# Graph layer and mixture of experts: order of x's loads, of the projections and of GpSimd's constants, and another way to the standard deviation

### What is the reference?

```python
def layer(x, adj, ...):                       # x 4096 x 128, adj 4096 x 4096, fp32
    h = layernorm(x)
    sim = tanh(adj * adj) * (adj > 0)
    new_adj = keep the 350 largest of each row of sim
    h2 = tanh(h @ W_proj + b_proj)
    x = x + relu(new_adj @ (h2 @ W_gcn) + b_gcn)
    z = layernorm(x)
    top 2 of 8 experts by z @ Wg.T + bg, softmax over the two
    return x + sum over the two of p * (relu(z @ W1[e].T + b1[e]) @ W2[e].T + b2[e])
```

### What does the change do?

SyncE issues x's piece 0, chunk 0, x's piece 1, chunk 1, x's piece 2, chunk 2 and so on. TensorE and ScalarE project one group of x ahead of the chunk that needs it, where it was two, and group n+1 is projected in the middle of chunk n's matmuls. GpSimd makes its constants once the first group of x is normalised, and the first four weight pieces are loaded after that, still after the last group of x. `norm_scale` gets mean and variance from one aggregating operation for each group of 128 rows, and the three Newton steps of the inverse square root are carried by two interleaved recurrences.

```diff
-        mean = sb("mean", [P, C])
+        moments = sb("moments", [P, C, 2])
+        mean = moments[:, :, 0]
...
         def norm_scale(eng, link, c0, n):
 
-            st, mn, vr, rs, tp = (a[:, c0:c0 + n] for a in (stats, mean, var, rstd, tmp))
-            eng.tensor_tensor(mn, st[:, :, 1], st[:, :, 4], ALU.add)
-            eng.tensor_tensor(vr, st[:, :, 2], st[:, :, 5], ALU.add)
-            link(eng.tensor_tensor(tp, st[:, :, 1], st[:, :, 4], ALU.subtract))
-            eng.tensor_scalar(mn, mn, 0.5, None, ALU.mult)
-            eng.tensor_scalar(vr, vr, 1.0 / D, EPS, ALU.mult, ALU.add)
-            link(eng.scalar_tensor_tensor(tp, tp, 0.25, tp, ALU.mult, ALU.mult))
-            link(eng.tensor_tensor(vr, vr, tp, ALU.add))
-
-            link(eng.tensor_scalar(rs.bitcast(i32), vr.bitcast(i32), -0.5, float(0x5F3759DF), ALU.mult, ALU.add))
+            for c in range(c0, c0 + n):
+                last = eng.bn_aggr(moments[:, c, :], stats[:, c, :])
+            link(last)
+            vr, rs, tp, tq = (v[:, c0:c0 + n] for v in (var, rstd, tmp, tmp2))
+            link(eng.tensor_scalar(vr, moments[:, c0:c0 + n, 1], EPS, None, ALU.add))
+            eng.tensor_scalar(rs.bitcast(i32), vr.bitcast(i32), -0.5, float(0x5F3759DF), ALU.mult, ALU.add)
             link(eng.tensor_scalar(vr, vr, -0.5, None, ALU.mult))
-            for step in range(3):
-                link(eng.tensor_tensor(tp, rs, rs, ALU.mult))
-                link(eng.tensor_tensor(tp, tp, vr, ALU.mult))
-                last = eng.scalar_tensor_tensor(rs, tp, 1.5, rs, ALU.add, ALU.mult)
-                if step < 2:
-                    link(last)
-            return last
+
+            link(eng.tensor_tensor(tp, rs, rs, ALU.mult))
+            link(eng.tensor_tensor(tp, tp, vr, ALU.mult))
+            for step in range(2):
+                eng.scalar_tensor_tensor(rs, tp, 1.5, rs, ALU.add, ALU.mult)
+                link(eng.scalar_tensor_tensor(tq, tp, 1.5, tp, ALU.add, ALU.mult))
+                link(eng.scalar_tensor_tensor(tp, tp, 1.5, tq, ALU.add, ALU.mult))
+            return eng.scalar_tensor_tensor(rs, tp, 1.5, rs, ALU.add, ALU.mult)
...
             load_x(0)
-            load_x(1)
             for n in range(NCH):
...
                 sp.dma_start(abuf[:, n % NBUF, :, :], adj_tiles[n // NK, n % NK, :, :, :]).then_inc(s_a[n % NBUF], 16)
-                if n == 0:
-                    load_x(2)
+                if n < 2:
+                    load_x(n + 1)
...
-            pool.wait_ge(s_xn1, NK)
-            for i in range(4):
-                load_weights(i)
+            pool.wait_ge(s_xn1, 1)
             pool.memset(ones_bf[:, :], 1.0)
...
-            for i in range(4, 6):
+            pool.wait_ge(s_xn1, NK)
+            for i in range(4):
                 load_weights(i)
...
-            turned_out(0)
             square_chunk(0)
+            turned_out(0)
+            tanh_chunk(0)
             projected_out(0)
-            tanh_chunk(0)
-            turned_out(1)
...
                     square_chunk(n + 1)
+                    if n == 0:
+                        turned_out(1)
                     tanh_chunk(n + 1)
-                if n == 0:
-                    projected_out(1)
-                    turned_out(2)
+                if n + 1 < NK:
+                    projected_out(n + 1)
                 if n + 2 < NK:
-                    projected_out(n + 2)
-                if n + 3 < NK:
-                    turned_out(n + 3)
+                    turned_out(n + 2)
...
             project(0)
-            turn_group(1)
...
                 for cc in range(CK):
+                    if n + 1 < NK and cc == CK // 2:
+                        project(n + 1) if n else turn_group(1)
...
                 if n == 0:
                     project(1)
-                    turn_group(2)
                 if n + 2 < NK:
-                    project(n + 2)
-                if n + 3 < NK:
-                    turn_group(n + 3)
+                    turn_group(n + 2)
```

More of the change, by code:

```diff
@@ L157, in gnn_moe_layer @@
         rowid = sb("rowid", [P, C], i32)
+        key = sb("key", [P, C])
+        tmp2 = key
         rowidf = sb("rowidf", [P, C])
         count = sb("count", [P, C])
-        key = sb("key", [P, C])
         keyrow = t_flat[0:1, 0:N]
@@ L640, in _ @@
             link(pool.tensor_scalar(is_p0[:, :], is_p1[:, :], -1.0, 1.0, ALU.mult, ALU.add))
-            for i in range(6, 8):
-                load_weights(i)
             pool.wait_ge(s_small, 112)
             link(pool.tensor_scalar(b2_f[:, :, :], b2_f[:, :, :], WS, 0.0, ALU.mult, ALU.add))
-            load_weights(8)
+            load_weights(4)
             link(pool.tensor_copy(b2_h[:, :, :], b2_f[:, :, :]))
-            load_weights(9)
+            load_weights(5)
             link(pool.tensor_tensor(b2_f[:, :, :], b2_f[:, :, :], b2_h[:, :, :], ALU.subtract))
-            load_weights(10)
+            load_weights(6)
             link(pool.tensor_scalar(b2_f[:, :, :], b2_f[:, :, :], is_p1[:, 0:1], 0.0, ALU.mult, ALU.add))
-            load_weights(11)
+            load_weights(7)
             link(pool.memset(b2_hl[:, :, :], 0.0))
@@ L695, in _ @@
             unit_column()
-            for i in range(12, 2 * NPC):
+            for i in range(NPC, 2 * NPC):
                 load_weights(i)
@@ L1216, in _ @@
             act.activation(wp_unit[0:D - 1, :], ps_cnt[0][0:D - 1, 0:D], ACT.Copy, scale=1.0 / WX).then_inc(s_wpu, 1)
+            square_chunk(0)
             turned_out(0)
-            square_chunk(0)
+            tanh_chunk(0)
             projected_out(0)
-            tanh_chunk(0)
-            turned_out(1)
             def tanh_rows(f, r):
```

### What did one profiled run look like?

How to read it: one execution, slowest core, us unless ns; L and a number is a source line. 1 busy time by engine, 2 the same in 40 slices (tenths; PEclk the granted TensorE clock), 3 DMA queues, 4 the chain that set the end, 5 groups by cost and what they waited for, 6 DMA issues and landing times.

```text
span 448.7 us, 7572 instructions
## 1 busy us (share of the span) xinstructions
PE 390.1 (87%) x2264; PEld 231.1 (51%) x2264; DVE 356.8 (80%) x946; ACT 329.7 (73%) x329; POOL 206.2 (46%) x296
## 2 busy tenths in 40 slices
PE   1899999999789889989999999999797999999500
PEld 1555434444244343435445544447595889999500
DVE  6999888783999999986788999985989767666435
ACT  2788999679879967979999889983454666666300
POOL 5049877000003600810720648854667777777700
PEclk9999999999999999999999999999898999999955
DMA  8829998866376956867875769825854555431069
GB/s 246 330 97 381 386 327 278 312 251 224 107 269 208 307 185 215 289 261 276 257 300 192 278 202 317 330 66 87 113 82 137 109 116 113 93 83 58 22 226 338
DMA packets 54259, 95.00 MB, mean 212 GB/s; under 512 B 34037, under 2 KB 41258, under 8 KB 46018
## 3 DMA queue, kind: packets, MB, share of 16 engines
q1 hardware_dynamic: 43584, 79.40, 53.8%
q0 software_dynamic: 5920, 12.78, 9.1%
q10 hardware_dynamic: 4706, 2.23, 1.7%
HBM read 77.90 MB, written 12.27 MB: 201 GB/s over the span
## 4 chain that ended last, share of the span: by engine, by line
PE 50%; DVE 27%; issue 9%; ACT 6%; DMA 5%; ACTq 1%; SPq 1%; POOL 0%; POOLq 0%; DVEq 0%
PE bank L1458 26%; PE bank L1586 6%; ACT tbuf L1198 4%; PE bank L1560 3%; PE bank L1562 3%; PE bank L1561 3%; PE bank L1587 3%; DVE marks L921 3%; DVE marks L924 3%; DMA tbuf<-expert_rows 2%; DVE rowbf L780 2%; DVE stats L745 1%; DMA abuf<-in_adj_tiles 1%; ACT tbuf L1202 1%; DVE tbuf L1105 1%
## 5 line engine op out<-in xcount | busy, mean ns | idle before, releaser
L1458 PE MATMUL bank<-tbuf,g_sb 128*128 128x512 f32 x512 | 235.0, 603 | 1.6 <-ACT tbuf L1202 1.6
L1458 PEld LDWEIGHTS bank<-tbuf,g_sb 128*128 128x128 f32 x512 | 93.4, 192 | 102.1 <-issue 99.4
L691 POOL DMA_INDIRECT routed_rows<-aug,slots x64 | 82.9, 1296 | 99.9 <-DVE base L904 82.2
L1198 ACT ACTIVATE tbuf<-abuf 128x2048 f32<-128x2048 f32 x64 | 121.5, 1898 | 8.1 <-DVE key L1082 3.5
L1202 ACT ACTIVATE tbuf<-tbuf 128x2048 f32<-128x2048 f32 x64 | 122.3, 1911 | 2.0
L705 POOL DMA_INDIRECT expert_rows<-abuf,xmeta x72 | 71.2, 988 | 26.6 <-issue 16.5
L924 DVE SCALAR_TENSOR_TENSOR marks<-abuf,marks 128x2048 bf16<-128x2048 int32 x32 | 73.1, 2285 | 0.8
L1586 PE MATMUL bank<-w2hl,tbuf 128*128 x288 | 53.9, 280 | 5.7 <-DVE tbuf L1105 5.7
L1587 PE MATMUL bank<-w2hl,tbuf 128*128 x288 | 51.9, 224 | 0.0
L1105 DVE SCALAR_TENSOR_TENSOR tbuf<-bank,tbuf 128x512 f16<-128x512 f32 x72 | 46.7, 685 | 5.7 <-ACT tbuf L1299 5.2
L1307 ACT ACTIVATE abuf<-bank,xmeta 128x128 f32<-128x128 f32 x72 | 22.9, 364 | 38.5 <-PE bank L1587 35.8
(11 more groups left out here) (247 smaller groups left out, 430.3 us busy)
## 6 DMA issues: line engine op xcount, KB each, us to landing
abuf<-in_adj_tiles SPq DMA_DIRECT2D x64, 1024.0 KB, 5.6
wstage<-in_w POOLq DMA_DIRECT2D x16, 256.0 KB, 7.2
tbuf<-expert_rows SPq DMA_DIRECT2D x8, 512.0 KB, 6.9
out<-xres ACTq DMA_DIRECT2D x8, 256.0 KB, 6.2
routed_rows<-pad SPq DMA_DIRECT2D x9, 130.0 KB, 2.6
expert_rows<-abuf,xmeta POOLq DMA_INDIRECT x72, 2.5
routed_rows<-aug,slots POOLq DMA_INDIRECT x64
abuf<-routed_rows SPq DMA_TRANSPOSE x40
```

The lines of the kernel that those rows point to most:

```text
L691: pool.indirect_dma_start(xs, bass.IndirectOffsetOnAxis(ap=slots[:, q, k * SUB + cc:k * SUB + cc + 1], axis=0), aug[:, q, k, cc, :], None) ...
L1198: act.activation(tbuf[:, n % NBUF, :, :], abuf[:, n % NBUF, :, :], ACT.Square).then_inc(s_sq, 1)
L1458: last = pe.matmul(ps_feat[ib % 2][:, :], g_sb[:, c, :], tbuf[:, buf, cc, :], start=(c == 0), stop=(c == C - 1))
```

### What were the times without the change?

| | us |
|---|---|
| time, median of 3 runs | 452.17 (451.25 to 452.74) |
| the profiled execution | 450.45 |
| its span | 448.7 |
| PE busy | 390.1 (87%) |
| DVE busy | 356.8 (80%) |
| ACT busy | 329.7 (73%) |
| POOL busy | 206.2 (46%) |

### Did it help?

The edit cost 2.1% of the run time.

The changed kernel took 460.47 us (median of 10 runs), the kernel before 451.25 us beside it: a ratio of 1.0214, 95% interval 1.0181 to 1.0246, so 9.2 us slower. The profiled execution took 460.24 us, its span is 458.5 us against 448.7.

What follows compares the result with a forecast made beforehand. It took VectorE to bound the first 30 us, normalising all of x before the mark that lets chunk 4 in. 452.2 + 3.2 (start losses) - 1.5 (later gain) = 453.9 us, range 450.8 to 456.3.

Steps and rivals of the forecast that it cites:

- its constants are not on the path: GpSimd's constants at the start: moved earlier, they may free or disturb VectorE by some tenths of a us.
- What bounds the start: First 30 us: VectorE normalises all of x before its first mark frees chunk 4's buffer; earlier chunks 0 to 3 gain nothing.
- The last piece of x behind chunk 1: Start of VectorE's work: 1.2 us new waiting plus about 0.4 us for 20 aggregations; first mark and chunk 4 1.6 us later.
- The projections' new order: Behind chunk 4: leftover projections and turns, and a copy of about 0.6 us before each chunk's features, cost 1.6 us more.
- The gain in `norm_scale`: VectorE's path, three blocks between 110 and 195 us: each series about 0.5 us shorter, -1.5 us in all.

### Why was the prediction right in direction and wrong in size?

Forecast were 453.9 us (450.8 to 456.3) and a slower kernel. It is slower, but at 460.5 us.

- **The main cause of the measured outcome, missed.** Of GpSimd the prediction said that its constants are not on the path, worth some tenths. It looked at the constants and not at the loads that moved with them in GpSimd's queue. The weight piece that TensorE needs first went from an issue at 49.4 us to one at 66.8 us, behind the building of the gate bias, and landed at 72.1 us; TensorE, done with everything else at 68.6 us, waited 3.6 us and ran the next two groups wholly or partly at half clock (2.05 against 1.13 us, 4.08 against 3.60 us). With only these issues moved forward again the kernel took 455.1 us instead of 460.5; with GpSimd's part of the change alone, the kernel before went from 451.9 to 464.1 us. This is the step that failed. The building itself took 11.6 us where it had taken 7.6; what lay beside it is shown in the last section. The constants, too, were put too low: in that kernel with GpSimd's part alone VectorE's first mark and chunk 4 came 1.8 us later, about 1.5 of them beside the constants.
- **What bounds the start: right.** The first mark of VectorE, behind all of x, lets chunk 4 in. Chunks 0 to 3 were squared 2.9 to 4.4 us sooner and the gain ended in the wait for chunk 4, 6.24 us long where it had been 0.56.
- **The last piece of x behind chunk 1: near in size, partly by luck.** Forecast was a mark 1.6 us later, 1.2 us of it for waiting and 0.4 for the aggregating steps; it came 1.9 us later. With the loads' order alone it came 1.2 us later. From the start of the last piece's statistics to the mark it is 12.75 us in the full change and 12.47 before, so the new steps cost 0.3 us, and 20 aggregations took 1.43 us, 0.07 each where 0.08 was estimated. But the prediction had VectorE ready near 15.1 us, and in the full change it was ready only at 16.6 us, with 1.2 us of that lost beside GpSimd's constants, and then waited 0.7 us for the piece. Two delays of much the same size lay over each other there, and it named one of them. Chunk 4 itself came 2.8 us later, since its transfer also grew, from 6.3 us behind the end of the first mark to 7.1.
- **The projections' new order: right in kind, too small.** Forecast were 1.6 us. Alone the order made the kernel 3.4 us slower, but only 1.8 of them were there at chunk 8, 1.3 of these between chunks 4 and 8; a further 1.3 us arose near 200 us, where the kernel with only x's loads moved lost as much; in the full change the delay grew by 3.7 us between chunks 4 and 8, because TensorE's wait was then 6.09 us long and the clock was at half for the work behind it (granted clock 0.66 between 40 and 50 us; four matmuls at 3.78 us and the next eight at 1.70 us, where it was 1.98 and 1.05 us at full clock, 2.5 us in all). The Trainium skill, page "TensorE: Matmul & The Clock Gate", section on the HAM clock gate, says that an idle array runs at 1.2 instead of 2.4 GHz; the trace agrees for the waits of 6.09, 3.63 and 7.68 us (groups of four matmuls at 3.78 us instead of 1.88, the product with the weight piece at about 2.05 instead of 1.13), while a wait of 2.97 us left the clock up. In the full change this loss did not count on top: with the old order put back the kernel still took 459.9 us, for the late weight piece set the time by itself.
- **The gain in `norm_scale`: right, less than half its size.** Forecast were 0.5 us for three calls, 1.5 us. One call saved 0.65 us, and the delay shrank by about that much five times, between chunks 23 and 56, 3.4 us in all. Alone, `norm_scale` made the kernel 3.9 us faster. The search for calls on the path had stopped at 195 us.

Together: the two losses at the start come to 6.5 us by chunk 8, the weight piece adds 5.2, `norm_scale` gives back 3.4, which is 8.3 us at chunk 62. The spans differ by 9.8 us; of the last 1.5 us 0.4 appear at chunk 63 and the rest behind it, and they were not followed (the spans of the kernel before beside the last runs alone lie between 448.3 and 450.1 us).

### What carries over to other kernels?

When a block of instructions moves in an engine's queue, list the transfers that the same queue issues and compare each one's issue time with the moment its data is wanted, for the first consumer on another engine above all. A term that seems to be worth tenths because its own results are not urgent can hide a transfer that is. And a late transfer takes the time of everything ahead of it: losses and gains upstream don't show until it is mended, so undo the parts one at a time and look at where the bound wait ends rather than at the total alone.

### What did the hardware show beside this?

GpSimd and VectorE got in each other's way where the constants moved to. In the changed kernel's timeline:

```profile
12.93 2.04 POOL L623 MEMSET bits<- 128x1 int32 x60
13.34 2.28 DVE L733 TENSOR_SCALAR xnt<-xres,moments,rstd 128x127 f32<-128x127 f32 x4
15.54 1.10 DVE L733 TENSOR_SCALAR aug<-xres,moments,rstd 128x127 f32<-128x127 f32 x4
...
57.42 2.38 DVE L919 SCALAR_TENSOR_TENSOR marks<-abuf,marks 128x2048 bf16<-128x2048 int32 x1
57.73 2.35 POOL L656 TENSOR_TENSOR roweq<-roweq,place 1x128 f32<-1x128 f32 x1
```

Four steps of VectorE take 2.28 us beside GpSimd's sixty small writes and 1.10 us just behind them. The tile view of the changed kernel shows that it is one step that was held (shortest, median and longest in ns):

```profile
L733 DVE TENSOR_SCALAR xnt<-xres,moments,rstd x8: 326/335/1710, 13.3 to 27.8; 128x127 f32<-128x127 f32 x8
```

If that was the first of the four, it ended at 15.05 us, just behind the last write at 14.97. In the kernel with GpSimd's part alone one such step took 1.74 us (from 14.27, with the writes ending at 15.93), and in the kernel with the weight pieces issued early 1.20 us (from 13.77, with the writes ending at 14.89): each time about as long as the writes still went on. A GpSimd step on one row takes 2.35 us beside a VectorE step of 2.38 us, where in the kernel before each of its three passes took 0.42 us:

```profile
67.69 0.42 POOL L661 TENSOR_TENSOR roweq<-roweq,place 1x128 f32<-1x128 f32 x1
```

So the gate bias, and the weight pieces behind it, were held up further: from its first write to the next weight issue it was 7.6 us before (65.65 to 73.30) and 11.6 us after (55.22 to 66.83). By an estimate from these rows, with the 7.6 us of before the weight piece would have been issued at 62.9 us and landed 5.3 us later, at 68.1, just ahead of the 68.6 us at which TensorE wanted it: in the full change the late place in the queue took all of its slack, and this holding up made the wait. No run shows that directly. The Trainium skill, page "SBUF — State Buffer", section "Who interferes with whom", says that the two engines share one pair of memory ports as an exclusive lock, and that a VectorE instruction with two inputs in that memory contends with a GpSimd instruction that reads it; the trace agrees for the 2.35 us of `roweq` beside `marks`, which had started first. That the held VectorE step beside the small writes has the same mechanism is not shown: no run moved these writes by themselves.
